# A two-layer graph network on one core: the order in which layer 1 takes its tiles of nodes

### What is the reference?

```python
def layer0(h):                          # result is added to x
    h_neigh = segment_sum(h[src], dst) / maximum(deg, 1.0)[:, None]
    return relu(h @ W_self + h_neigh @ W_neigh + b)

def layer1(h):                          # result is added to x
    xs = h[src]
    a = relu(concatenate([xs, h[dst]], 1) @ We1 + be1)
    m = sigmoid(a @ We2 + be2) * xs
    m_sum, m_max = segment_sum(m, dst), segment_max(m, dst)
    h2 = relu(concatenate([m_max, m_sum, h], 1) @ Wn1 + bn1)
    return h2 @ Wn2 + bn2 + h
```

### What does the change do?

The map from block of 128 ranks to tile changes. With k the block (0 has the heaviest nodes), the tile becomes min(2k, 2T - 1 - 2k): blocks 0, 97, 1, 96, ... are taken in this order, the last two being the two middle ones. The same map is applied the other way round in `tile_rank`: tile t holds block t/2 if t is even, and T - 1 - (t - 1)/2 if it is odd. Tiles keep their nodes; only their positions in the order of layer 1 differ.

```diff
--- before.py
+++ after.py
@@ -946,7 +946,18 @@
                 half = slice(h * (P // 2), (h + 1) * (P // 2))
                 st.done(v.tensor_copy(iota_hi2[half, h, :, :], bc(iota_p[half, 1:T + 1], 2)))
             st.done(v.tensor_copy(iota_run[:, :], iota_i[:, :]))
-            st.done(v.tensor_copy(tile_rank[:, :], tile_i[:, :]))
+            half_i, odd_i = icols[:, 0:1], icols[:, 1:2]
+            half_f, odd_f = cols[:, 0:1], cols[:, 1:2]
+            half_shift = P.bit_length()
+            st.done(v.tensor_single_scalar(half_i, tile_i[:, :], half_shift, ALU.logical_shift_right))
+            st.link(v.tensor_single_scalar(odd_i, tile_i[:, :], half_shift - 1, ALU.logical_shift_right))
+            st.link(v.tensor_single_scalar(odd_i, odd_i, 1, ALU.bitwise_and))
+            st.done(v.tensor_copy(half_f, half_i))
+            st.link(v.tensor_copy(odd_f, odd_i))
+            st.link(v.tensor_scalar(tile_rank[:, :], half_f, -2.0, float(T - 1), ALU.mult, ALU.add))
+            st.link(v.scalar_tensor_tensor(out=tile_rank[:, :], in0=tile_rank[:, :], scalar=odd_f, in1=half_f,
+                                           op0=ALU.mult, op1=ALU.add))
+            st.done(v.tensor_scalar(tile_rank[:, :], tile_rank[:, :], float(P), 1.0, ALU.mult, ALU.add))
 
             def rows_of(at, after):
 
@@ -1135,6 +1146,9 @@
             st.link(v.tensor_single_scalar(icols[:, :], icols[:, :], P.bit_length() - 1, ALU.logical_shift_right))
             st.done(v.tensor_copy(cols2[:, :], icols2[:, :]))
             st.link(v.tensor_copy(cols3[:, :], icols[:, :]))
+            st.link(v.tensor_scalar(cols[:, :], cols3[:, :], -2.0, float(2 * T - 1), ALU.mult, ALU.add))
+            st.link(v.scalar_tensor_tensor(out=cols3[:, :], in0=cols3[:, :], scalar=2.0, in1=cols[:, :],
+                                           op0=ALU.mult, op1=ALU.min))
             st.link(v.scalar_tensor_tensor(out=cols[:, :], in0=cols2[:, :], scalar=float(T), in1=cols3[:, :],
                                            op0=ALU.mult, op1=ALU.add))
             st.done(v.tensor_copy(rec[:, :, WORDS - 1], cols[:, :]))
```

### What did one profiled run look like?

The page is one execution under the profiler, slowest core; times in us unless marked ns, Lnnn a source line. Parts: engine busy times, 40 slices in busy tenths (PEclk is TensorE's granted clock), DMA queues, the critical chain, the costliest instruction groups (busy, mean ns, idle before and its releaser), DMA issues.

```text
span 5433.9 us, 105141 instructions
## 1 busy us (share of the span) xinstructions
PE 2013.7 (37%) x18241; PEld 1777.4 (33%) x18241; DVE 4035.2 (74%) x8508; ACT 2774.4 (51%) x7285; POOL 3687.3 (68%) x3830
## 2 busy tenths in 40 slices
PE   0005899999999998000111111111111111111110
PEld 0004888888888888000000000101011111111110
DVE  6788788888888886006777778878888888887770
ACT  7304777887888886003444444444445444544440
POOL 5545216777777777767777777777777777766547
PEclk9999999999999999555555555555555555555555
DMA  7610315555555555554434444444444444443440
GB/s 212 166 24 27 41 52 173 160 160 158 163 160 160 158 163 167 158 156 101 124 113 124 124 122 125 124 133 126 132 133 135 133 142 136 142 134 118 123 98 24
DMA packets 491280, 696.11 MB, mean 128 GB/s; under 512 B 249885, under 2 KB 339843, under 8 KB 491163
## 3 DMA queue, kind: packets, MB, share of 16 engines
q0 software_dynamic: 181472, 381.28, 26.1%
q1 hardware_dynamic: 228085, 172.05, 10.3%
q10 hardware_dynamic: 81638, 141.95, 7.8%
HBM read 513.68 MB, written 163.18 MB: 125 GB/s over the span
## 4 chain that ended last, share of the span: by engine, by line
PE 22%; issue 20%; POOL 19%; DVE 17%; DMA 8%; ACT 7%; ACTq 4%; DVEq 3%; POOLq 0%; SPq 0%
POOL counts_f L580 13%; PE ps_acc L1867 10%; PE ps L1859 9%; DMA counts_f<-early_rows 5%; POOL extra_f L580 4%; DVE act_w L1450 4%; ACT counts_f L1627 3%; DMA counts_f<-hA_table,stage 2%; DVE pre L1444 2%; DVE run_max L1467 2%; ACT msg L1726 1%; DVE z L1456 1%; POOL out_dram L727 1%; ACTq L1726 1%; DVE pre L1059 1%
## 5 line engine op out<-in xcount | busy, mean ns | idle before, releaser
L580 POOL DMA_INDIRECT counts_f<-hA_table,stage x2144 | 2070.9, 966 | 794.3 <-issue 632.1
L1627 ACT ACTIVATE counts_f<-ps 128x784 bf16<-128x784 f32 x1568 | 1269.3, 823 | 468.6 <-PE ps L1859 385.7
L1444 DVE TENSOR_TENSOR pre<-counts_f,ps 128x512 f32 (+1 forms) x862 | 588.6, 683 | 825.2 <-SPq L897 316.9
L580 POOL DMA_INDIRECT extra_f<-hA_table,estage x984 | 932.1, 947 | 314.4 <-issue 290.4
L1726 ACT ACTIVATE msg<-counts_f,gate (+1 forms) x3448 | 921.5, 337 | 315.9 <-ACT gate L1721 293.8
L1867 PE MATMUL ps_acc<-pieces_f,counts_f 128*128 128x192 bf16 x9604 | 1021.3, 247 | 2.4 <-issue 2.4
L1867 PEld LDWEIGHTS ps_acc<-pieces_f,counts_f 128*128 128x128 bf16 x9604 | 885.7, 138 | 3.3 <-issue 2.8
L1859 PE MATMUL ps<-hot 128*128 128x196 bf16 x6272 | 820.6, 253 | 127.0 <-ACT counts_f L1627 106.5
L1938 PE MATMUL ps_acc<-ident,h_tile 128*64 128x128 f32 x98 | 38.6, 394 | 2210.3 <-DVE cat L1503 2210.3
L1721 ACT ACTIVATE gate<-z,be_col (+1 forms) x862 | 256.2, 297 | 1165.1 <-DVE z L1456 820.5
L1938 PEld LDWEIGHTS ps_acc<-ident,h_tile 128*64 128x64 f32 x98 | 12.6, 129 | 2226.4 <-issue 2226.4
(11 more groups left out here) (231 smaller groups left out, 2853.5 us busy)
## 6 DMA issues: line engine op xcount, KB each, us to landing
early_rows<-extra_f SPq DMA_DIRECT2D x294, 384.0 KB
counts_f<-early_rows ACTq DMA_DIRECT2D x98, 1152.0 KB
counts_f<-hA_table,stage POOLq DMA_INDIRECT x2144
counts_f<-counts_f SPq DMA_DIRECT2D x67, 288.0 KB
extra_f<-hA_table,estage POOLq DMA_INDIRECT x984
own<-own_rows ACTq DMA_DIRECT2D x98, 130.0 KB
hA_table<-node ACTq DMA_DIRECT2D x98, 96.0 KB
ranked_rows<-zeros SPq DMA_DIRECT2D x1, 3724.0 KB, 50.4
```

The costliest lines, as they stand in the source:

```text
L580: return pool.indirect_dma_start(to, None, table, bass.IndirectOffsetOnAxis(ap=idx, axis=axis))
L1444: v.tensor_tensor(pre[:, :, :], rows[:, :, D:WROW], ps_b[:, bass.ds(i & 1, 1), :].to_broadcast([P, SLOTS, H]), ALU.add).then_inc(s_pre, 1)
L1627: act.activation(counts[:, c, nodes, :].rearrange("p (b h) t -> p b (h t)", h=2), ps_pairs[g & 1][:, :].rearrange("p (b w) -> p b w", b=BA ...
```

### What were the times without the change?

| | |
|---|---|
| time, median of 3 | 5438.78 us (5437.1 to 5440.79) |
| profiled execution, its time / its span | 5435.6 us / 5433.9 us |
| VectorE busy | 4035.2 us (74%) |
| GpSimd busy | 3687.3 us (68%) |
| ScalarE busy | 2774.4 us (51%) |
| TensorE busy | 2013.7 us (37%) |
| HBM traffic | 125 GB/s over the span |

### What happened to the run time?

Faster: a run takes 2.3% less time than it did.

| | before | changed |
|---|---|---|
| median of 4 | 5437.94 us | 5311.46 us (5310.13 to 5312.76) |
| ratio | | 0.9768, 95% interval 0.9751 to 0.9785 |
| profiled execution, time / span | 5435.6 / 5433.9 us | 5312.76 / 5311.1 us |
| first ring gather starts | 2450.8 us | 2452.8 us |
| last ring gather starts | 5293.9 us | 5171.9 us |

The whole gain lies between the first and the last gather into the ring: 2843.1 us before, 2719.1 us after. What stands ahead of layer 1 took 2 us longer in the profiled execution, and the stretch behind the last gather, which is mostly the 98 scatters of the output, did not move.

What follows compares the result with a forecast made beforehand. GpSimd's 2144 ring gathers were taken to bound layer 1, which sets the end: 5438.8 - 162 us of idle time + 16 us (about 15 for stalls, 1 for small operations) = 5293 us, range 5272 to 5345 us.

Steps and rivals of the forecast that it cites:

- The limit: Layer 1: GpSimd's ring gathers set the pace throughout, 55.2 us a pair of tiles against VectorE's 52.3 us.
- The ring: Layer 1's 32 columns: can fill during a light tile, 29 columns by the heavy tile's first release, about 17 released.
- The rival: Layer 1: ring too shallow, GpSimd stalls 4.2 us in all 49 pairs, 206 us, about 5483 us; slower given 0.04.
- 162 us saved: Layer 1: GpSimd's idle time beyond issue gaps, 794.3 - 632.1 us, nearly all after 4000 us, disappears.
- 15 us back: Layer 1: estimated loss of about 15 us from stalls where the ring fills all the same.
- The early rows: VectorE in layer 1: 4.2 us wait behind each light tile remains, but falls where the ring can fill meanwhile.
- The small operations: Ranking: the extra small operations of the change cost 1 us.

### Why was the prediction right, and which term was too large?

**The limit.** The prediction said that GpSimd's gathers into the ring set layer 1 and that GpSimd loses time only among the light tiles. Right. This is the main cause of the gain: before, GpSimd stood still for 120.7 us beyond its ordinary gap of 0.3 us, at 43 gathers, all after 4600 us, until ScalarE released ring columns; after, for 9.0 us at 5 gathers. Layer 1's gathers took 2843.1 us from first to last before and 2719.1 us after, 55.5 us a pair of tiles, where the prediction had set 55.2 us for GpSimd and 52.3 us for VectorE. With the same operations and the old order the kernel took 5442.1 us beside 5442.9 us of the kernel before, so it is the order and nothing else. With the lightest tiles first, 117.9 us of stalls stood at the other end and the time was 5441.2 us, so it was not the place of the light tiles but their being together.

**The ring.** The prediction said that the ring takes up the swing of one light tile. Right: with four light tiles in a row 48 us of stalls were there and the kernel took 5359 us, with sixteen 110 us and 5428 us. With a ring of 16 columns in place of 32 both orders took the same, 5888 and 5886 us, so the order gains nothing without the room in the ring (that edit also halves the units in which column numbers are loaded, so the size of the loss is not the depth's alone). The rival, that the ring is too shallow and GpSimd stalls in every pair for 4.2 us, 206 us in all, did not come: the 5 stalls that are left lie before 3000 us, in the pairs of the heaviest and lightest tiles.

**The saving was set too high.** The prediction counted as saved all of GpSimd's idle time that the profile did not put down to "issue", 794.3 - 632.1 = 162 us. GpSimd's waits of the kernel before, over the whole layer (us in total, times, longest):

```profile
POOL counts_f L580 <- ACTq L1762: 64.1, 34, 10.0
POOL counts_f L580 <- ACTq L1790: 61.7, 49, 6.6
POOL counts_f L580 <- ACTq L1777: 26.0, 33, 2.5
POOL counts_f L580 <- ACTq L1797: 8.8, 29, 0.3
...
POOL counts_f L580 <- DMA stage<-stream: 1.5, 5, 0.3
```

These five rows are 150 waits with 162.1 us together. But a gather is preceded by 0.30 us of idle time even when nothing holds it up; where ScalarE's release happens to be the latest event, this gap is put down to ScalarE. 150 x 0.3 = 45 us of the 162 were ordinary gaps, and 117 us stalls; by the timeline, gather by gather, the stalls are 120.7 us. The row with 29 waits of at most 0.3 us shows it plainly: it holds no stall at all. (The 632.1 us of "issue", which the prediction spread over all gathers, also hold 21.1 us that stand once before the first gather and are no part of the gathers' pace.) The same rows after:

```profile
POOL counts_f L580 <- ACTq L1804: 24.7, 57, 3.3
POOL counts_f L580 <- ACTq L1791: 11.5, 34, 1.5
POOL counts_f L580 <- ACTq L1776: 9.9, 31, 0.8
POOL counts_f L580 <- ACTq L1811: 7.3, 24, 0.3
POOL counts_f L580 <- DMA stage<-stream: 2.4, 8, 0.3
```

Together 55.8 us in 154 waits, of which 46 us are such gaps, and about 10 us stalls, by the timeline 9.0. So the term "162 us saved" should have been about 120, and the term "15 us back", which was set by estimate, measured 9 us.

**The sum as measured.** Stalls 120.7 - 9.0 = 111.7 us less; gathers shorter, 2070.9 to 2058.4 us, 12.5 us; start 2.0 us later; the stretch behind the last gather 0.8 us shorter. Together 123.0 us, and the spans differ by 122.8 us (5433.9 and 5311.1). The medians differ by 126.5 us, against 145 us forecast. Without any stall and with nothing else changed, the kernel before would have come to 5437.9 - 120.7 = 5317 us; 5311 us was reached only because the gathers also became shorter. Without that the time would have been nearer to 5324 us. So a part of the forecast's closeness is luck: it saved 41 us too much, and 12.5 us that it had not thought of came in on the same side.

Why the gathers shortened the traces show in part. All but 0.4 us of the surplus over 0.946 us a gather lies on gathers that started while VectorE's addition to the running sum or its running maximum was open: 42.2 us in 549 such starts before, 30.1 us in 471 after. That is 12.1 of the 12.5 us. Every gather that started 0.05 to 0.25 us after such an operation had begun was long, that is, busy for over 0.97 us, 203 before and 157 after. With the addition cut to one element, in a kernel that stalls nowhere, the gathers' busy time fell from 2070.1 to 2054.8 us. Why fewer gathers start in that moment in the new order is not shown.

**The early rows.** The prediction took the wait of 4.2 us for early rows as one part of VectorE's 23.9 us in a light tile, and said that behind a light tile it would stay but fall where the ring can fill. Right in effect. VectorE's waits for early rows (us in total, times, longest), before and after:

```profile
DVE pre L1444 <- DMA counts_f<-early_rows: 131.6, 41, 10.5
```

```profile
DVE pre L1458 <- DMA counts_f<-early_rows: 146.6, 40, 8.6
```

They did not shrink; they only stand apart now, and taking them away by an earlier load left the time at 5320.7 us, ratio 0.9773, no better than the 0.9768 of the change. But the wait weighed more in the cause than the text made of it. In the kernel before, the earlier load alone, with the old order, gave 5352.2 us, 91 us less, and left 24 us of stalls. Light tiles made VectorE the slower side mostly because the load of their rows began too late in a short tile. The alternating order leaves as many of these waits as before, 40 against 41, but puts a long tile between two of them. That GpSimd hardly stalls at them any more is measured; that the ring empties in the long tile and so has room for the next wait is the likely reason, and its filling was not traced.

**The small operations.** 1 us was set for them. The kernel that has them with the old order differs by a ratio of 0.9999 (0.9990 to 1.0009) and began its gathers at 2450.9 us, as the kernel before (2450.8 us), so the 2 us by which the changed kernel began later are not shown to be theirs.

The Trainium skill, "Perfetto Trace Analysis", section Optimization Strategy, says that where the most contended engine changes over time, interleaving the regimes may help. The trace agrees: the two regimes are seen as 158 gathers in 200 us at the heavy end (2700 to 2900 us) and 100 in 190 us at the light one, and interleaved one by one they run at 154 between 2500 and 2700 us and at 157 to 160 from there on. The grain is given by the ring here.

### What carries over to other kernels?

When a producer and a consumer are coupled by a ring, and which of them is slower changes with the size of the work item, order the items so that each stretch of one kind fits the ring: one light item after one heavy one kept 93% of the stalls away here, blocks of four 60%, blocks of sixteen 9%. Before that, look at what makes the consumer slow in small items; here a load issued at a fixed point, after the fifth chunk of a tile that in the light case has seven, made 97 of 121 us of stalls, and to move it was worth 91 us without any change of order. And when stalls are added up from a table of waits, take the ordinary gap before each instruction off every one of them, or more than a quarter of the forecast is air (45 of 162 us here).

### What did the runs show of the hardware?

Indirect DMAs issued back to back by GpSimd started every 1.25 us at the median in every kernel, 0.946 us busy (0.949 us in three kernels on one chip) and 0.30 us of gap. One in six to ten took over 0.97 us, nearly all of them up to 1.23 us (297 of 2144 before, 218 in the changed kernel).

These long ones hang on one moment: the gather starts while VectorE has an addition or a maximum of 128x256 fp32 open whose two inputs are both in SBUF. Such an operation takes 0.42 us. Gathers that started 0.05 to 0.25 us after it had begun were long in 157 of 157 cases in the changed kernel and in 203 of 203 before, the longer the sooner they started: 1.17 us on average at 0.05 to 0.10 us, 1.01 us at 0.20 to 0.25 us. From 0.30 us on none was (191 and 150 cases). Operations with an input in PSUM did not do it: inside them, with no such addition or maximum open, 1 of 686 starts was long in the changed kernel and none of 574 before. With the addition cut to one element a partition and no stall in either kernel, the layer's gathers took 2706.7 us from first to last, against 2721.9 us.

The Trainium skill, "SBUF — State Buffer", section Who interferes with whom, says that a VectorE instruction with two SBUF inputs contends with a GpSimd instruction that reads SBUF, but infers that `tensor_tensor` does not hold up the generation of descriptors. By the counts above the first agrees with the traces, if a gather's reading of its indices is such a read, and the inference does not: 41 to 47% of the gathers that started inside such a `tensor_tensor` were lengthened. Which access of the gather is held up, no run here separates.

VectorE's operations did not get longer beside a GpSimd that hardly rests: each chunk's first operation took 683 ns on average in both kernels, and a chunk took 2.46 us between two starts before and after (5071.30 to 5073.76 us before, 3152.94 to 3155.40 us after).
